# A graph stage's last loop: turning back one tile earlier, with unread products between

**Profile.** One profiled execution on the slowest core, in us unless ns is written; L12 is line 12 of the kernel. 1 busy time (PEld: TensorE's weight loads), 2 busy tenths in 40 slices (PEclk: granted clock), 3 DMA queues, 4 the chain that ended last, 5 costly groups with the idle time before them and its releaser, 6 DMA issues. The chain is left out here.

```text
span 1650.7 us, 23005 instructions
## 1 busy us (share of the span) xinstructions
PE 1462.0 (89%) x7448; PEld 1103.9 (67%) x7449; DVE 736.8 (45%) x1438; ACT 644.4 (39%) x1118; POOL 353.2 (21%) x339
## 2 busy tenths in 40 slices
PE   5988799769999955799999899996999999989998
PEld 3565455555666634678778778775787788768833
DVE  6978540256000145566765765668541222223300
ACT  0123222414555531576775775764311222221100
POOL 0000000004322364211111111110022546653200
PEclk9999799756999985799999999998899999999999
DMA  3000695033666662042343433460243556654211
GB/s 93 0 0 0 268 409 214 25 108 103 211 204 219 202 203 82 19 67 42 57 70 45 57 57 40 55 153 1 78 99 101 169 193 205 203 182 110 62 31 31
DMA packets 114375, 184.39 MB, mean 112 GB/s; under 512 B 23264, under 2 KB 45792, under 8 KB 114305
## 3 DMA queue, kind: packets, MB, share of 16 engines
q0 software_dynamic: 39952, 72.72, 20.1%
q1 hardware_dynamic: 74333, 110.73, 19.3%
q10 hardware_dynamic: 20, 0.00, 0.0%
HBM read 95.01 MB, written 70.41 MB: 100 GB/s over the span
## 5 line engine op out<-in xcount | busy, mean ns | idle before, releaser
L1223 POOL DMA_DIRECT2D X<-OUTS x70 | 59.3, 848 | 366.7 <-ACT OUTS L1374 301.6
L1287 DVE TENSOR_TENSOR PTL<-turn,PTH 125x1000 fp32r<-125x1000 f32 (+1 forms) x160 | 121.8, 803 | 34.7 <-ACT PTH L1387 34.2
L275 PE MATMUL pA<-hot_src,hot_dst 125*125 125x500 bf16 (+1 forms) x576 | 114.9, 359 | 22.2 <-DVE hot_src L232 22.2
L1266 DVE CUSTOM_DVE_ANT_0 PROB<-score,NM 125x1250 f32<-125x1250 f32 x80 | 116.4, 1455 | 17.2 <-PE score L1469 17.1
L1387 ACT ACTIVATE PTH<-turn 125x1000 fp32r<-125x1000 f32 (+1 forms) x160 | 102.0, 690 | 52.5 <-PE turn L1504 52.2
L1092 PEld LDWEIGHTS mbank<-SLOTST,W 128*128 128x128 f32 x752 | 93.0, 197 | 42.9 <-issue 41.8
L984 DVE SCALAR_TENSOR_TENSOR X<-RES,m_WEIGHT,X 125x512 f32<-125x512 f32 x40 | 30.0, 751 | 200.2 <-DMA RES<-m_rows_out,m_INDEX 199.8
L275 PEld LDWEIGHTS pA<-hot_src,hot_dst 125*125 125x125 bf16 x576 | 74.5, 143 | 60.8 <-DVE hot_src L232 32.2
L1504 PE MATMUL turn<-IDENT,PROB 125*125 125x125 f32 x800 | 106.5, 282 | 9.7 <-DVE PTL L1287 9.0
L1366 ACT ACTIVATE PROB<-PROB,TOP 125x1250 f32<-125x1250 f32 x80 | 107.2, 1340 | 15.5 <-DVE TOP L1266 14.8
L1504 PEld LDWEIGHTS turn<-IDENT,PROB 125*125 125x125 f32 x800 | 99.0, 195 | 18.1 <-issue 17.6
(11 more groups left out here) (375 smaller groups left out, 2897.8 us busy)
## 6 DMA issues: line engine op xcount, KB each, us to landing
X<-OUTS POOLq DMA_DIRECT2D x70, 250.0 KB, 4.0
W<-w SPq DMA_DIRECT2D x32, 512.0 KB, 4.5
WRAW<-out_w POOLq DMA_DIRECT2D x16, 1024.0 KB, 7.0
f_rows_in<-BLANK SPq DMA_DIRECT2D x2, 7424.0 KB, 50.9
m_rows_out<-BLANK SPq DMA_DIRECT2D x1, 14080.0 KB, 38.0
SLOTS<-f_rows_in SPq DMA_DIRECT2D x50, 256.0 KB, 2.7
m_rows_out<-OUT SPq DMA_DIRECT2D x47, 256.0 KB, 3.4
f_rows_out<-BLANK SPq DMA_DIRECT2D x1, 6912.0 KB, 44.7
```

Of the source, the lines that this page charges most:

```text
L275: last = nc.tensor.matmul(blocks5(out), hot_dst[:, s * TP:(s + 1) * TP], five(hot_src[:, s * N + c0:s * N + c0 + w]), start=opening and s ...
L1266: nc.vector.tensor_tensor_reduce(out=five(PROB[u % 3][:, :]), in0=blocks5(score[0:TP, 0:1280]), in1=five(k.NM[:, u % NT, :]), scale=1.0, s ...
L1287: nc.vector.tensor_tensor(pt_tiles(PTL, u, t0, n), turn_tiles(t0, n), pt_tiles(k.PTH, u, t0, n), ALU.subtract).then_inc(prob_low, 1)
```

**Starting point.**

| what | value |
|---|---|
| median of 3 runs | 1648.8 us |
| profiled execution: its own time, its span | 1652.42 us, 1650.7 us |
| mean granted TensorE clock | 0.931 |
| last product of z (L566) ends | 305.7 us |
| granted clock goes from 1.00 to 0.50 | 309.0 us |
| scaling of the first 500 columns ends, first turning back starts | 310.5 us, 310.66 us |
| additions of tiles 0, 1, 2 start | 311.89, 313.44, 315.58 us |
| first turning of XN starts | 315.72 us |
| VectorE's work on one tile: add, statistics, their mean and variance, reciprocal, normalise | 0.69, 0.70, 0.18, 0.13, 0.55 us |
| turnings of tiles 5 and 6 start | 335.11, 339.42 us |
| last XN written, last route ends | 348.63 us, 354.72 us |
| granted clock from 311 to 380 us | 0.50 |
| first instructions of the next stage | 356.2 us |

**Task.**

```python
def _L0_gnn_ref(x, edge_index, adj_norm_sp, W, b, gamma, beta):
    ...
    agg = jax.ops.segment_sum(x[src], dst, num_segments=x.shape[0])
    h = x + agg
    z = h @ W.T + b
    mean = jnp.mean(z, axis=0)
    var = jnp.mean((z - mean) ** 2, axis=0)
    out = gamma * (z - mean) * jax.lax.rsqrt(var + BN_EPS) + beta
    return out
...
x = x + _L0_gnn_ref(_layernorm(x, axis=-1), ...)
x = x + _L0_ffn_ref(_layernorm(x, axis=-1)[None], ...)   # starts with x_flat @ router_w
```

**Change tried.** Two tiles are turned back ahead of the loop in place of three. Within the loop, tile t + 2 is turned back before tile t is turned, in place of after it. A product of the matrix of ones with 256 columns of the weights follows each turning back, in every one of the 11 iterations, and four such products with 512 columns stand between the product z and the first turning back. They go to the bank of `column_mean`, which is not read any more by then.

```diff
-    def tensor(self, nc, k, pe, behind=None):
+    def tensor(self, nc, k, pe, behind=None, ahead=None):
 
         for t in range(NT + 1):
+            if ahead:
+                ahead(t)
             if t < NT:
                 pe.wait_ge(self.rows, t + 1)
...
                 pe.wait_ge(k.router_in, 48)
+                def keep_clock(w):
+
+                    nc.tensor.matmul(column_mean[:, 0:w], k.ONES[:, :], k.WT[:, 0, 0:w], start=True, stop=True)
+
+                pe.wait_ge(total_step, 4)
+                for i in range(4):
+                    keep_clock(512)
                 pe.wait_ge(squared, 3 * DC)
-                for t in range(3):
+                for t in range(2):
                     turn_back(t)
 
-                def back_and_route(t):
-
-                    if t + 3 < NT:
-                        turn_back(t + 3)
-                    route(t)
-
-                nextnorm.tensor(nc, k, pe, back_and_route)
+                def back_ahead(t):
+
+                    if t + 2 < NT:
+                        turn_back(t + 2)
+                    keep_clock(256)
+
+                nextnorm.tensor(nc, k, pe, route, back_ahead)
```

**After the run.** The kernel now needs 0.9% less time.

The changed kernel takes 1633.63 us (median of 6 runs, 1630.84 to 1641.5) where the kernel before takes 1648.43 us beside it (1646.22 to 1652.59): a ratio of 0.991, 95% interval 0.9886 to 0.9935, some 15 us less. The prediction was 1650 us; the case it priced as its rival, 1632 us, is the one that came.

The account below looks back on a forecast made before the run. A cross-engine chain at clock 0.50 bound the closing loop; afterwards TensorE's 0.89 + 0.86 + 1.70 + 0.86 = 4.31 us a tile kept the period, with 1 to 2 us more at the end: 1650 us, range 1631 to 1653.

Parts of the forecast that it names:

- the case it priced as its rival: Closing loop: the products hold the full clock, 354.7 us becomes about 338, kernel 1632 us; chance of faster 0.34.
- What bounds the loop: Graph stage's closing loop: a chain across engines (turning, turning back, VectorE, next turning) at clock 0.50, 4.31 us a tile.
- The price of the added product at half clock: Closing loop: 256 columns, two passes, cost about 0.86 us per tile, filling TensorE's free time.
- The loop at full clock: Closing loop: TensorE about 2.15 us, VectorE binds at some 2.3; eight tiles save 2.0 us each, end shrinks 6 to 3.
- I expect it to fall here too: Before the loop, after the four products: under 2 us of work in 6, so the clock falls to half.
- The half-clock loop, with its low-column routing, not to win it back: Closing loop: once at clock 0.50 it stays there, at 4.31 us a tile, with 1 to 2 us more at the end.

**Why the prediction was wrong.**

Main cause, measured outright: the closing loop runs at 2.17 us a tile in place of 4.31, because two things come together. The new order takes TensorE off the chain that crossed the engines, and the added 256-column products bring TensorE to full clock (1.00 in place of 0.50), at which its work per tile is no more than VectorE's. The changed kernel took 1633.63 us where the kernel before took 1648.43. With the order and without any product the kernel took 0.9962 of the time before; with the products in the old order 0.9985, within its interval of no change; with the order and the loop's products, without the four ahead, 0.9907; the whole change 0.991. The first two gains add up to some 9 us; together they give 15.

The whole kernel's time also moves with stages that the change doesn't touch. The closing part alone, from the start of the scaling to the next stage's first instructions, shows the same more sharply, in one profiled execution of each kernel:

| kernel | closing part, us | one tile, us | granted clock in the loop |
|---|---|---|---|
| before | 48.6 | 4.31 | 0.50 |
| new order, no added product | 41.3 | 3.36 | 0.50 |
| new order, four products ahead | 40.7 | 3.36 | 0.50 |
| old order, all added products | 44.0 | 3.44 at full clock | 1.00 from 316.2 to 340.1 us |
| new order, products in the loop | 33.5 | 2.17 at full clock | 1.00 from 317.7 us |
| the whole change | 32.2 | 2.17 | 1.00 |

What about the added product brings the clock up stays open: it is wider than the transposes and the routing products, and it is no transpose. No run varied its width or put another kind of work in its place.

The measured time lies inside the range of 1631 to 1653 us that was given with the forecast of 1650, but only because that range reached down to the rival case.

Point by point:

- **What bounds the loop: right.** The prediction read a chain from the turning through the turning back to VectorE and on to the next turning, and took the turning back off it. With the order alone a tile went from 4.31 to 3.36 us, and VectorE's wait for the turned-back tile from 2.04 to 1.10 us.
- **The price of the added product at half clock: right.** The prediction put 0.89 + 0.86 + 0.86 us on a turning, a turning back and a product. In the kernel with the order and the loop's products, before its clock came back, the turning at 314.12 us was followed by the next at 316.72 us: 2.60 us, and the sum is 2.61. Its 4.31 us a tile, with 1.70 us of routing on top, was never seen as a steady period: in every profiled loop that had the products the clock was back before the third turning, or never gone.
- **The loop at full clock: right in kind, with a slip in its sum.** The prediction priced it, as its rival case, at VectorE's 2.3 us a tile and 1632 us in all; it measured 2.17 us and 1633.63 us. Its own terms, eight tiles at 2.0 us and 3 us at the end, make 19 us to the last route, not the 16.7 between its 354.7 and 338 us. Measured from the start of the scaling, the last route came 17.7 us sooner, and 1.3 us of that was lost again behind it. That 1632 us came so near is in part luck.
- **"I expect it to fall here too": wrong in the profiled execution of the changed kernel, right in two kernels that share parts of it.** The prediction compared the wait for the scaling and for the first normalised tile with a stretch where 2.11 us of mostly short transposes in 4 had lost the clock. In the profiled execution of the changed kernel the clock stayed at 1.00 there, through a stretch with TensorE busy 1.67 us in 4. In the kernel with the order and the four products ahead it did fall, at 310.1 us, and with the products in the old order at 309.4 us. The last of these is telling: up to its fall TensorE did the same work as in the changed kernel, four products, three turnings back, at the same distances (the first turning back 1.5 us behind the products, the third 1.5 us behind the first), and one execution kept the clock where the other lost it. So whether it falls in this gap is not settled by that work alone, and these profiles are of one execution each.
- **"The half-clock loop, with its low-column routing, not to win it back": the step that failed, and it fails even where the clock does fall.** The prediction held that the loop, once at half clock, stays there. In the new order with the four products ahead left out, the clock fell at 307.4 us and was back at 317.7 us, after the loop's first two 256-column products, and that kernel took 1630.56 us where the kernel before took 1645.05 beside it, the whole gain; without the loop's products it stayed at 0.50 for the whole loop although TensorE was busy for 10.00 of 10 us. The prediction looked at the added product only as 0.86 us of work that fills TensorE's free time, and so found a period of 4.31 us as before. That was no steady state: the loop with the products brought the clock up, and at the upper clock TensorE's work per tile, the product included, takes about half the time. It was not that TensorE was busier, since it was fully busy without the products too; it was the kind of work.

The Trainium skill, TensorE: Matmul & The Clock Gate, section "Part 4: PE-mode transpose", says that the clock's full level doesn't engage for transposes, which don't count as work of TensorE in the same way. The loop in the new order without added products agrees as far as it goes: it is busy for 10.00 of 10 us and sits at 0.50, but it holds routing products of 16 columns beside its transposes, so it doesn't test transposes alone. That sentence, read beside the question of what the loop lacked, could have pointed to the added products as the missing kind of work.

At the end a little was given back. The last route now ends at 333.49 us, where it ended at 354.72 us, but the next stage starts 2.7 us after it and not 1.5 us: the profile's waits name the store of the normalised rows. The queue waits 5.1 us for it in both kernels; before, it then waited another 1.1 us for TensorE, now 0.2 us. So the store, which the last routes at half clock used to cover, ends the stage now. This was read from the traces and not tried by a run.

**What to carry to other kernels.**

A loop that hangs between two engines has to be priced at both TensorE clocks, and a filler product is not only time taken from TensorE: in a loop of transposes and very short products at half clock, a wide product that nobody reads can pay for itself. Here it brought some 9 us beyond the new order's 6, and next to nothing without the new order, as the two engines then still waited for each other. So first take TensorE off the chain (3.36 us a tile here), then add the product (2.17 us). Test the parts by themselves: here the four products ahead, which looked like the part that saves the clock, gave nothing clear of noise in the kernel's time, and the ones in the loop carried the gain.

**What the runs showed of the hardware that was not expected.**

TensorE busy for 10.00 of 10 us did not bring the clock up: with the order alone it was at 0.50 from 306.3 us to the stage's end, in transposes of 128 columns and products of 16. With one 256-column product per tile added it went from 0.50 to 1.00 at 317.7 us, behind the second of these products.

The clock can also fall while TensorE is at work: with the products in the old order it went to 0.50 at 340.1 us, during a route, in a microsecond in which TensorE was busy for 1.00 us. The loop had run at 1.00 for over 20 us with a wait of 1.05 us in every tile; what was new in this tile was that no turning back was left to do. In the kernel with the new order and the four products ahead it fell during a turning back. And the time that it holds differs: in the changed kernel it fell at 334.6 us, 1.9 us after the end of the last wide product and 1.2 us after that of the last route, where the kernel before held it for 3.3 us after the last wide product, with TensorE idle.
